# Reordering the first group's DMA issues: the moves of the last batches' values go ahead of the second group's weights, the residual and the output weights

## The edit

In the first group the 14 moves are issued right after the loads of the context and the cross-attention weights. Behind them come the second group's Q, K and V weights, then the residual `acc`, the first group's output weights, three small tensors, and the second group's output weights. The loop over the groups starts one later. No transfer is added or taken away, and the other engines' programs are the same.

```diff
             sp.dma_start(wq_raw, weights[NG, Q_].rearrange("p (k n) -> p k n", k=KD)[:, :, 0:D]).then_inc(d_wq, 16)
-            sp.dma_start(acc[:], x.rearrange("(t p) d -> p t d", p=P)).then_inc(d_x, 16)
-            sp.dma_start(raw[:, O_, :], weights[0, O_]).then_inc(d_w[O_], 16)
-            sp.dma_start(w2_s[:], w2).then_inc(d_small, 16)
-            sp.dma_start(b1_s[:], b1).then_inc(d_small, 16)
-            sp.dma_start(b2_s[:], b2).then_inc(d_small, 16)
             def move_values(g):
...
             def next_weights(m, g):
...
-            with sp.Fori(1, NG) as g:
+            move_values(1)
+            for m in (Q_, K_, V_):
+                next_weights(m, 1)
+            sp.dma_start(acc[:], x.rearrange("(t p) d -> p t d", p=P)).then_inc(d_x, 16)
+            sp.dma_start(raw[:, O_, :], weights[0, O_]).then_inc(d_w[O_], 16)
+            sp.dma_start(w2_s[:], w2).then_inc(d_small, 16)
+            sp.dma_start(b1_s[:], b1).then_inc(d_small, 16)
+            sp.dma_start(b2_s[:], b2).then_inc(d_small, 16)
+            next_weights(O_, 1)
+            with sp.Fori(2, NG) as g:
                 for m in (Q_, K_, V_):
                     next_weights(m, g)
                 move_values(g)
                 next_weights(O_, g)
```

## The computation

```python
q = jnp.einsum('bsd,hed->bhse', x, W_Q)
k = jnp.einsum('bsd,hed->bhse', x, W_K)
v = jnp.einsum('bsd,hed->bhse', x, W_V)
scores = jnp.einsum('bhse,bhme->bhsm', q, k) * scale      # causal mask, softmax -> pattern
z = jnp.einsum('bhsm,bhme->bhse', pattern, v)
out = jnp.einsum('bhse,hde->bsd', z, W_O)
# x = layernorm(x + out)
# x = layernorm(x + cross-attention to ctx, 16 heads of 16)
# x = layernorm(x + softmax-weighted mixture of 8 low-rank experts)
```

## Baseline

| what | value |
|---|---|
| median of 3 runs | 287.11 us (286.37 to 288.02) |
| profiled execution: its own time, its span | 289.82 us, 288.1 us |
| TensorE matmuls busy | 276.5 us, 96% of the span |
| VectorE, ScalarE, GpSimd busy | 53%, 52%, 33% |
| share of the chain that ended last: TensorE; DMA; SP's queue | 89%; 3%; 3% |
| granted TensorE clock, strip of 40 slices of 7.2 us | 9 (full) in all but slice 5 (28.8 to 36.0 us), which has 7 |

### Profiler output for the unedited kernel

The page is one execution under the profiler, slowest core; times in us unless marked ns, Lnnn a source line. Parts: engine busy times, 40 slices in busy tenths (PEclk is TensorE's granted clock), DMA queues, the critical chain, the costliest instruction groups (busy, mean ns, idle before and its releaser), DMA issues.

```text
span 288.1 us, 8162 instructions
## 1 busy us (share of the span) xinstructions
PE 276.5 (96%) x3404; PEld 244.3 (85%) x3404; DVE 152.2 (53%) x315; ACT 150.3 (52%) x306; POOL 93.7 (33%) x114
## 2 busy tenths in 40 slices
PE   8999699999999999999999999999999998999992
PEld 4788599889999998999998899999898766889992
DVE  3767367440225443023444211554798999466684
ACT  3583367652057755116776412744669966743233
POOL 7514046510026631001663101502304575521012
PEclk9999799999999999999999999999999999999998
DMA  7994000071000044100005100100000000000012
GB/s 227 261 290 154 11 2 2 2 288 39 2 2 2 2 167 140 18 2 2 2 5 209 27 15 2 72 7 0 2 2 3 2 2 2 2 1 2 0 40 91
DMA packets 9459, 15.17 MB, mean 53 GB/s; under 512 B 3600, under 2 KB 6416, under 8 KB 9424
## 3 DMA queue, kind: packets, MB, share of 16 engines
q1 hardware_dynamic: 9280, 14.53, 15.8%
q10 hardware_dynamic: 144, 0.13, 0.1%
HBM read 12.82 MB, written 0.92 MB: 48 GB/s over the span
## 4 chain that ended last, share of the span: by engine, by line
PE 89%; DMA 3%; SPq 3%; ACT 2%; DVE 1%; issue 1%; POOL 0%; POOLq 0%
PE b_vo L1142 30%; PE b_qk L1142 29%; PE b_st L1216 5%; PE b_z L1233 4%; PE b_st L1142 3%; PE b_st L1200 2%; SPq L314 2%; PE b_z L1455 2%; PE b_qk L1413 2%; DMA xraw<-xT 2%; PE b_z L1249 2%; PE b_st L1424 1%; PE b_vo L1442 1%; PE b_vo L1381 1%; DMA v<-v 1%; PE b_z L1142 1%
## 5 line engine op out<-in xcount | busy, mean ns | idle before, releaser
L507 ACT COPY qkT<-b_qk 128x448 f32<-128x448 f32 x64 | 34.0, 533 | 58.7 <-PE b_qk L1142 56.8
L390 POOL TENSOR_TENSOR w_l<-raw,w_h 128x256 fp32r<-128x256 f32 (+1 forms) x43 | 41.4, 975 | 52.6 <-ACT w_h L493 52.6
L1142 PE MATMUL b_qk<-xt_h,w_h 128*128 128x448 f32 x120 | 44.9, 374 | 0.0
L1142 PE MATMUL b_qk<-xt_h,w_l 128*128 128x448 f32 x120 | 44.0, 367 | 0.0
L1142 PE MATMUL b_qk<-xt_l,w_h 128*128 128x448 f32 x120 | 43.9, 366 | 0.0
L383 POOL TENSOR_TENSOR probs<-probs,rinv 120x448 f32<-120x448 f32 x16 | 15.1, 944 | 61.9 <-DVE rinv L827 61.9
L816 DVE TENSOR_TENSOR probs<-b_st,mask 120x448 f32<-120x448 f32 x16 | 10.0, 624 | 47.0 <-PE b_st L1216 47.0
L846 DVE TENSOR_TENSOR acc<-b_vo,acc 128x512 f32<-128x512 f32 (+1 forms) x16 | 10.0, 625 | 44.4 <-PE b_vo L1142 44.4
L1142 PE MATMUL b_vo<-w_h,z_h 128*128 128x256 f32 x112 | 31.7, 283 | 0.0
L1142 PE MATMUL b_vo<-w_h,z_l 128*128 128x256 f32 x112 | 31.3, 280 | 0.0
L1142 PE MATMUL b_vo<-w_l,z_h 128*128 128x256 f32 x112 | 31.3, 280 | 0.0
(11 more groups left out here) (181 smaller groups left out, 599.8 us busy)
## 6 DMA issues: line engine op xcount, KB each, us to landing
raw<-weights SPq DMA_DIRECT2D x17, 512.0 KB, 5.2
acc<-x SPq DMA_DIRECT2D x1, 896.0 KB, 5.5
v<-v SPq DMA_DIRECT2D x56, 16.0 KB
raw<-weights SPq DMA_DIRECT2D x2, 384.0 KB, 7.4
out<-acc SPq DMA_DIRECT2D x3, 256.0 KB, 2.2
ctx_raw<-ctxT SPq DMA_DIRECT2D x2, 238.0 KB, 7.8
xraw<-xT SPq DMA_DIRECT2D x2, 224.0 KB, 3.3
xraw<-xT SPq DMA_DIRECT2D x1, 448.0 KB, 5.2
```

The source lines that it names most:

```text
L390: pool.tensor_tensor(cols(w_l), cols(raw), cols(w_h).bitcast(F32), ALU.subtract).then_inc(w_lo[m], 1)
L507: act.copy(dst[:, (n // 2) * HALF:(n // 2 + 1) * HALF], b_qk[n % 2][:, 0:HALF]).then_inc(qk_evac, 1)
L1142: last = pe.matmul(out_, a, b, start=(start and n == 0), stop=(stop and n == len(steps) - 1), **kw)
```

## Measured

Change in run time: -0.53%.

The change made the kernel a little faster: 286.08 us (16 executions, 285.08 to 287.08) against 287.62 us before, measured beside it (16 executions, 286.19 to 288.05). The ratio is 0.9947, with a 95% interval of 0.9932 to 0.9962: a gain of 1.54 us, where the forecast (283.2 us from 287.1) meant 3.9.

The account below looks back on a forecast made before the run. TensorE (96% busy) was taken to bound the kernel; removing 4.2 us of stall and slow clock gave 287.1 - 4.2 = 282.9, and a little off the gain for the price and other waits made 283.2 us, 8 in 10 between 281.9 and 285.3.

Parts of the forecast that it names:

- what bounds the kernel: Whole kernel: TensorE, 96% busy, standing still once where the change acts, 2.43 us in the first group's first weighted sum.
- the wait would go: First group's first weighted sum: moves land by about 28.5 us, wanted at 30.7, so the 2.43 us stall and clock dip go.
- the price of what moves back: Second group's Q, K, V weights: issue moves from 18 to about 25 us; Q lands at 30.8, K at 31.5, read near 32.5.
- The rival, K's weights landing so late that TensorE stops: K's weights land some 4 us later, ScalarE holds up the third head's query copies: 287.5 us, up to 288.6 with more waits.
- 287.1 - 4.2 = 282.9: Whole kernel: the late moves' full cost comes off the time before, as TensorE is full from there to the end.
- term of 4.2 us for the late moves: First to second head's transposes, 12.20 us against 7.94 for the next: 2.43 us of standing and about 1.8 of slow clock.

## Looking back

### Why the prediction was right about the mechanism and wrong about its size

**The main cause of the outcome.** The change takes away TensorE's wait for the moved values in the first group, and in most executions of the kernel before that wait cost about 1.5 us: 287.62 us became 286.08. Three measurements show it. Moving the 14 transfers ahead, with the residual and the output weights left in their old place, gave 285.44 us against 287.27, the ratio of the whole change (0.9948 and 0.9947). Putting only the load of the V weights behind them, which was enough to end the wait, gave 286.23 us against 287.90 (0.9943). And 1.6 us of extra matmuls, put into the wait of the unchanged order, left the time as it was (287.95 us against 287.90, ratio 1.002, 0.9994 to 1.0046): about that much idle time stood there in a common execution.

**Right: what bounds the kernel, and that the wait would go.** The prediction said that TensorE stands still once in this stretch, for the last moves, and that with the new order these land in time. In the trace of after the weighted sum runs its 64 matmuls in 1.16 us without a pause, and the step from the first head's transposes to the second's fell from 12.04 to 7.87 us.

**Right: the price of what moves back.** It foresaw that the second group's weights would be issued at about 25 us, and that ScalarE, reading them near 32.5 us, would not wait. They were issued from 25.00 us, read at 32.71 us, and no wait stands there. The rival, K's weights landing so late that TensorE stops, didn't happen.

**Wrong: the size of the term, and the number it was taken from.** The step that failed is the subtraction "287.1 - 4.2 = 282.9": its term of 4.2 us for the late moves (2.43 us of standing and 1.8 of slow clock) measured 1.54 us in the median. The 4.2 us were read nearly right from the trace; the step of 12.20 us starts in the timeline and ends in the chain of waits, 0.16 us apart, and within the timeline it is 12.04. But they were read from an execution that took 289.82 us and subtracted from the median of others. From its own execution they lead to 289.82 - 4.17 = 285.65 us, within 0.5 us of the 286.08 us measured. The sign was on the table: the profiled execution stood 2.7 us above the median of 287.11 us and above the highest of the three timed ones (288.02 us). Two further traces of the kernel before bear this out, at 290.53 and 291.59 us with 4.56 and 4.80 us over the 7.87 us that the step between the heads takes after the change.

**What the traced executions had that most had not: the half clock, and part of the wait.** In the first trace TensorE stood for 2.43 us and then worked at a granted clock of 0.50 (the 1.2 GHz level) past 36 us, which cost another 1.74 us. The median lacks this: keeping TensorE busy through the wait gained nothing, and the common executions of before have a mean granted clock of 0.994 to 1.00, as after has, where two of the three traced ones have 0.990 and the other 0.991. When the moves were held back, so that the traced wait was 3.78 us, the half clock cost 3.12 us in the trace, all four executions showed a lower mean clock (0.986 to 0.992), and the kernel took 292.24 us against 287.27. So the price of a wait jumps when the clock falls behind it: pauses of 2.43 to 2.93 us were followed by the half clock in the three traces, and those of about 1.5 us, by the mean clock of the common executions, were not. The wait itself was longer in the three traces too: a 16 KB load of instructions ran just ahead of the last move there, and one row of that move started only when it ended, which put the move's end back by 0.6 us in the first trace and 0.9 in the others. By this estimate 1.74 and 0.6 of the 2.6 us between the 4.17 read and the 1.54 measured are accounted for. The Trainium skill, "TensorE: Matmul & The Clock Gate", Part 1, describes the clock as having two levels and says that where it changes depends on a free-running rhythm of the chip and differs between runs of one kernel. The traces agree as to the levels (0.50 and 1.00, with values between only in windows that hold a change) and as to the place of the change (in the first trace the clock was down when TensorE went on, in the other two it fell 0.7 and 0.2 us later); no run here shows the rhythm itself.

**What stays open.** A common execution of the unchanged kernel was not traced, so that its wait of about 1.5 us is inferred from the kernel whose wait was filled with matmuls, and from the times of the traced executions less what their traces show, not seen. That the load of instructions is what makes an execution dear is not shown: no run moved it. All three traced executions were dear, where 7 of 57 timed ones were; if tracing made no difference, three out of three would come up about twice in a thousand (7/57 cubed), so that tracing may itself make this kernel dearer, though the traced executions of the five other kernels lay within 0.8 us of their medians. And the half clock is not the only source of dear executions: of the 7, three have a mean clock of 0.990 to 0.992 and four 0.996 to 0.997, within the range of the common ones.

### What to carry to other kernels

Subtract what a trace shows from the time of the traced execution, and hold that execution against the median first: where it lies some us above, part of what it shows is not in the median and can't be gained there. A wait of TensorE whose cost includes a fall of the clock is not one number; price it with and without the fall, and give both. On a queue that issues in order, small transfers that somebody waits for belong ahead of large loads that are wanted later, and moving a single load can be enough.

### What the runs showed of the hardware

The issue of a 512 KB load on SP's queue doesn't always take the same time. Of the three loads ahead of the moves, the longest issue took 1.03 us in the first trace of before (the others 0.34 and 0.36), 0.94 and 1.23 us in the second and third, 1.32 us in the kernel with the moves held back and 0.73 us in the one whose wait was filled with matmuls; in after the three took 0.36 to 0.38 us each. What stands behind in program order pays for it. What makes an issue long is not shown; full DMA engines alone are not it, since the issue of 0.73 us began at 18.75 us, and from 18.5 to 19.0 us the DMA engines moved nothing in that trace.

In the first trace an idle time of 2.43 us was followed by the half clock, and TensorE worked at it from 33.15 us until some way past 36 us, at a cost of 1.74 us. After 2.67 and 2.93 us it cost 1.89 and 1.87 us. After 3.78 us the slow stretch was about twice as long, and cost 3.12 us.

A small transfer can be held up by a load of instructions that no line of the kernel asks for: in the three traces of before one row of the last move started at the end of such a load (31.05 + 0.88 us and 31.92, 31.43 + 1.19 and 32.61, 32.50 + 1.19 and 33.68).
